# Adding the spectral part through an accumulating DMA, and row modes in single precision on two partition halves

### What does this kernel compute?

```python
# x: (8, 32, 512, 512) float32
Wc = einsum('or,rijc->oijc', proj, coeff_real) + 1j * einsum('or,rijc->oijc', proj, coeff_imag)
x_ft = rfftn(gn(x), axes=(-2, -1))
out_ft[:, :, :32, :32] = einsum('bcij,oijc->boij', x_ft[:, :, :32, :32], Wc)
x1 = x + irfftn(out_ft, s=(512, 512), axes=(-2, -1))
out = x1 + conv5x5(reflect_pad(gn(x1), 2), weight)
```

### Which lines change?

The spectral part is made by two single-precision matmuls per pair, one on each partition half, from a copy of the pair's modes (`staged`) that ScalarE makes. ScalarE scales `area` into SBUF (`spectral`), and a DMA issued by GpSimd adds that to the ring. The row modes are kept in single precision, even rows on partitions 0 to 63 and odd rows on 64 to 127, two channels to a group; the pass `low_rows` is gone. The operands R and Q move from GpSimd to VectorE.

```diff
@@ tensor
 def add(p, back):
-    pe.wait_ge(edge_rows, p.b + 1)
+    pe.wait_ge(is_staged, nth(p) + 1)
     if not isinstance(nth(p), int) or nth(p) - back > 0:
-        pe.wait_ge(x1_ready, nth(p) - back)
+        pe.wait_ge(add_kept, nth(p) - back)
     for j in range(2):
-        for basis, begin in ((cols_hi, True), (cols_lo, False)):
-            last = nc.tensor.matmul(
-                area[1 if p.c % 3 == 2 else 0][:, j],
-                row_modes[:, p.par, :, :, ds(p.i * 12 + 2 * p.c + j, 1)].rearrange(
-                    "p m c q -> p (m c q)"),
-                basis[:], start=begin, stop=not begin)
+        half = slice(64 * j, 64 * j + 64)
+        last = nc.tensor.matmul(
+            area[1 if p.c % 3 == 2 else 0][:, j],
+            staged[half, p.c % 3], cols[half], start=True, stop=True)
     last.then_inc(add_done, 1)
-def rows(b, o, place, bank):
-    pe.wait_ge(one_ready, b * C + o + 1)
-    lhs = y_one[:, place].rearrange("p d m -> p (d m)")
-    nc.tensor.matmul(row_banks[bank], lhs, rows_hi[:], start=True, stop=False)
-    nc.tensor.matmul(row_banks[bank], lhs, rows_lo[:], start=False, stop=True
-                     ).then_inc(rows_done, 1)
+def rows(b, g, place, bank):
+    pe.wait_ge(one_ready, b * GROUPS + g + 1)
+    for n in range(2):
+        lhs = y_one[:, place, n]
+        for basis, begin in ((rows_hi, True), (rows_lo, False)):
+            for j in range(2):
+                last = nc.tensor.matmul(
+                    row_banks[bank][64 * j:64 * j + 64, 2 * Q * n:2 * Q * (n + 1)], lhs,
+                    basis[:, 2 * Q * j:2 * Q * (j + 1)], start=begin, stop=not begin)
+    last.then_inc(rows_done, 1)
@@ scalar
+def stage(p):
+    if not isinstance(nth(p), int) or nth(p) > 2:
+        act.wait_ge(add_done, nth(p) - (1 if isinstance(p.i, int) and p.c < 2 else 2))
+    act.wait_ge(edge_rows, p.b + 1)
+    nc.scalar.copy(staged[:, p.c % 3].rearrange("p (m c) -> p m c", m=KB),
+                   row_modes[:, p.par, :, :, ds(p.i * 6 + p.c, 1)].rearrange("p m c q -> p m (c q)")
+                   ).then_inc(is_staged, 1)
+def keep_add(p):
+    act.wait_ge(add_done, nth(p) + 1)
+    if not isinstance(in_x1(p), int) or in_x1(p) > 0:
+        act.wait_ge(x1_in[area_of(p)], in_x1(p))
+    nc.scalar.activation(spectral[:, area_of(p)], area[area_of(p)][:], ACT.Copy,
+                         scale=cur[:, p.par, ALPHA:ALPHA + 1]).then_inc(add_kept, 1)
 def border(p):
-    act.wait_ge(x1_ready, nth(p) + 1)
+    act.wait_ge(x1_in[area_of(p)], in_x1(p) + 16)
@@ scalar, period
     high(ch, P_, count(v))
     keep_triple(ch, count(v))
+    maybe(border, ch, 6, has_next)
+    maybe(keep_add, ch, 7, has_next)
+    maybe(keep_add, ch, 8, has_next)
+    high(u, R_, count(ch))
     keep_y0(v)
     high(ch, Z_, count(v))
     border 7, border 8
-    high(u, R_, count(ch))
     keep_q(ch)
-    maybe_border(ch, 9, has_next)
     high(u, Q_, count(ch))
     rows (where with_rows)
     high(ch, I_, ...)
+    maybe(keep_add, ch, 9, has_next)
+    for k in range(10, 13):
+        maybe(stage, ch, k, has_next)
@@ gpsimd
+def add_x(p):
+    pool.wait_ge(xl[p.c % CHUNK], loaded(p))
+    pool.wait_ge(add_kept, nth(p) + 1)
+    nc.gpsimd.dma_start(x_ring[:, place(p):place(p) + 2, 1:W + 1], spectral[:, area_of(p)],
+                        accum_op=ALU.add).then_inc(x1_in[area_of(p)], 16)
 def period(ch, with_rows, has_next):
     make_z(ch)
-    make_r(u)
-    make_q(u)
+    for k in (7, 8, 9):
+        add_x(pair(ch, k, has_next))
@@ vector
-def low_rows(b, par, o, bank): ...
-def x1(p):
-    loaded(p)
-    dve.wait_ge(add_done, nth(p) + 1)
-    rows = x_ring[:, place(p):place(p) + 2, 1:W + 1]
-    nc.vector.scalar_tensor_tensor(rows, area[1 if p.c % 3 == 2 else 0][:],
-                                   cur[:, p.par, ALPHA:ALPHA + 1], rows,
-                                   ALU.mult, ALU.add).then_inc(x1_ready, 1)
+def make_r(u): ...   # R operand, as on gpsimd before
+def make_q(u): ...   # Q operand, as on gpsimd before
@@ vector, period
     e(pair 4, pair 5)
-    x1(pair 7), x1(pair 8)
+    make_r(u)
     e(pair 6)
+    make_q(u)
+    low(u, R_)
     low(ch, Z_)
     make_p(u)
-    low(u, R_)
+    low(u, Q_)
-    make_y2(v)
-    x1(pair 9)
     make_i(ch)
-    low(u, Q_)
+    make_y2(v)
     low(ch, I_)
-    low_rows, twice (where with_rows)
```

More of the change, by code:

```diff
@@ L72, in constant_tables @@
     rows = (H // STRIPS * strip + 2 * k - 1 + r) % H
+    rows = rows.reshape(STRIPS, 2, Q // 2, 2).transpose(3, 0, 1, 2)
     ang = 2 * np.pi * k1.reshape(-1, 1) * rows.reshape(1, -1) / H
@@ L404, in _ @@
                 def _(pool):
-                    for n, t in enumerate((proj_all[:], w_group[:], cols_lo[:])):
+                    for n, t in enumerate((proj_all[:], w_group[:])):
                         if n:
@@ L780, in two_conv_layers @@
             center = sb("center", [P, 2, len(CENTERED), 2, 2 * C], F16)
-            row_modes = sb("row_modes", [P, 2, KB, C, Q + 2], F16)
-            y_modes = sb("y_modes", [P, 2, MODES])
+            HALF = Q // 2
+            row_modes = sb("row_modes", [P, 2, KB, C, HALF + 1])
+            y_modes = sb("y_modes", [P, MODES])
             y_src = sb("y_src", [P, M2, 2, KI, 4], F16)
@@ L791, in two_conv_layers @@
             xl = [sem(f"xl{i}") for i in range(CHUNK)]
-            add_done, x1_ready, bordered, e_ready = sem("add_done"), sem("x1_ready"), sem("bordered"), sem("e_ready")
+            add_done, add_kept = sem("add_done"), sem("add_kept")
+            x1_in = [sem(f"x1_in{i}") for i in range(2)]
+            bordered, e_ready = sem("bordered"), sem("e_ready")
             pt_ready = [sem(f"pt_ready{k}") for k in range(PRODUCTS)]
@@ L800, in two_conv_layers @@
             y2_stored = [sem(f"y2_stored{i}") for i in range(2)]
-            y_in = [sem(f"y_in{i}") for i in range(2)]
+            y_in = sem("y_in")
             center_in = [sem(f"center_in{i}") for i in range(2)]
             src_ready, one_ready = sem("src_ready"), sem("one_ready")
-            rows_done, rows_high, rows_low = sem("rows_done"), sem("rows_high"), sem("rows_low")
+            is_staged = sem("is_staged")
+            rows_done, rows_kept = sem("rows_done"), sem("rows_kept")
             moved, edge_rows = sem("moved"), sem("edge_rows")
-            pe_waits, sp_waits = sem("pe_waits"), sem("sp_waits")
+            pe_waits, sp_waits, pool_waits = sem("pe_waits"), sem("sp_waits"), sem("pool_waits")
             SRC = 3
+            GROUPS = C // 2
             xv = x.rearrange("b c (q m) w -> b m c q w", m=2)
@@ L848, in place, with area_of, in_x1, loaded @@
                 return 2 * (p.c % CHUNK)
+            def area_of(p):
+                return 1 if p.c % 3 == 2 else 0
+            def in_x1(p):
+                if area_of(p):
+                    return (p.b * (PAIRS // 3) + p.i * 2 + p.c // 3) * 16
+                return (p.b * (PAIRS - PAIRS // 3) + p.i * 4 + 2 * (p.c // 3) + p.c % 3) * 16
+            def loaded(p):
+                s = p.c % CHUNK
+                per = 64 * ((PAIRS + CHUNK - 1 - s) // CHUNK)
+                extra = {0: 16, 4: 32}.get(s, 0)
+                value = p.b * (per + extra) + p.i * 64 + 64 * (p.c // CHUNK) + 64
+                if s == 0:
+                    value = value + 16
+                if isinstance(p.i, int) and p.c == PAIRS - 1:
+                    value = value + 32
+                return value
             def two(ring, ch, slot):
@@ L970, in sample @@
                         periods(sp, b, par, has_next, one)
-                    for b in range(2):
-                        load_modes(b, b)
+                    load_modes(0)
                     load_center(0, 0)
@@ L977, in _ @@
                         load(pair(first, k))
+                    sp.wait_ge(src_ready, 2)
+                    load_modes(1)
                     for k in range(6, 9):
@@ L1005, in make_z @@
                         make(v, Z_, two(e_ring, v, 2), two(e_ring, v, 0))
-                    def make_q(u):
-                        pool.wait_ge(e_ready, nth(pair(u, 1 if short(u) else 3)) + 1)
-                        make(u, Q_, two(e_ring, u, 2), two(e_ring, u, 1))
+                    def add_x(p):
+                        if p is None:
+                            return
+                        pool.wait_ge(xl[p.c % CHUNK], loaded(p))
+                        pool.sem_inc(pool_waits, 1)
+                        pool.wait_ge(add_kept, nth(p) + 1)
+                        pool.sem_inc(pool_waits, 1)
+                        nc.gpsimd.dma_start(x_ring[:, place(p):place(p) + 2, 1:W + 1], spectral[:, area_of(p)],
+                                            accum_op=ALU.add).then_inc(x1_in[area_of(p)], 16)
                     def period(ch, with_rows, has_next):
-                        v, u = before(ch), after(ch)
+                        v = before(ch)
                         if short(v):
@@ L1017, in period @@
                         make_z(ch)
```

(154 more changed lines are left out.)

66 lines of the change are left out of this document (22 added, 44 removed).

### What did one profiled run look like?

The page is one execution under the profiler, slowest core; times in us unless marked ns, Lnnn a source line. Parts: engine busy times, 40 slices in busy tenths (PEclk is TensorE's granted clock), DMA queues, the critical chain, the costliest instruction groups (busy, mean ns, idle before and its releaser), DMA issues.

```text
span 4724.8 us, 154990 instructions
## 1 busy us (share of the span) xinstructions
PE 4291.9 (91%) x59666; PEld 2402.1 (51%) x59666; DVE 4407.0 (93%) x4548; ACT 2027.7 (43%) x3246; POOL 1244.8 (26%) x535
## 2 busy tenths in 40 slices
PE   7999995379999999899999999999999999999998
PEld 3444444145554555455545554555455545555555
DVE  8898897899999999999999999999999999999998
ACT  1222221245544554455445544554455445544444
POOL 0000000033333333333333333333333333333332
PEclk9998996689999999999999999999999999999999
DMA  9898893245665566556655665566556655565665
GB/s 400 364 395 347 359 396 102 64 109 143 150 147 140 144 150 146 137 143 150 147 141 143 150 147 141 143 150 148 140 144 149 147 138 145 148 150 145 154 155 122
DMA packets 372647, 830.51 MB, mean 176 GB/s; under 512 B 70144, under 2 KB 71424, under 8 KB 339328
## 3 DMA queue, kind: packets, MB, share of 16 engines
q1 hardware_dynamic: 372352, 826.53, 62.2%
HBM read 554.66 MB, written 271.58 MB: 175 GB/s over the span
## 4 chain that ended last, share of the span: by engine, by line
DVE 43%; issue 17%; PE 6%; ACT 5%; SPq 4%; DVEq 2%; POOL 2%; DMA 2%; ACTq 1%; POOLq 0%
DVE e_ring L1333 11%; DVE x_ring L1318 10%; DVE split L1347 5%; PE acc L1048 5%; DVE y L1364 4%; DVE y L1356 4%; ACT split L1173 4%; DVE point L1338 3%; DVE row_modes L1286 3%; SPq L909 2%; POOL point L997 2%; DVE point L1342 1%; DMA x_ring<-x 1%; ACT row_modes L1153 1%; SPq L926 1%
## 5 line engine op out<-in xcount | busy, mean ns | idle before, releaser
L1048 PE MATMUL acc<-split,taps 64*64 64x512 f16 x43104 | 2596.9, 378 | 146.7 <-DVE y L1356 76.4
L1048 PEld LDWEIGHTS acc<-split,taps 64*64 64x64 f16 x43104 | 1437.0, 107 | 1152.8 <-issue 318.4
L1347 DVE SCALAR_TENSOR_TENSOR split<-point,cur,split 128x1032 f16<-128x1032 f32 (+1 forms) x872 | 1159.3, 1334 | 154.2 <-ACT split L1173 153.9
L997 POOL TENSOR_TENSOR point<-e_ring 128x1032 f32<-128x1032 f32 (+1 forms) x352 | 829.3, 2356 | 1636.6 <-DVE split L1347 1628.0
L1173 ACT ACTIVATE split<-point,cur 128x1032 f16<-128x1032 f32 (+1 forms) x872 | 968.5, 1134 | 45.3 <-PE acc L1048 25.3
L997 POOL TENSOR_TENSOR point<-x_ring 128x1032 f32<-128x1032 f32 (+1 forms) x176 | 413.7, 2350 | 1081.3 <-DVE e_ring L1333 864.9
L295 DVE BATCH_NORM_STATS2 bn<-x_pair 128x6 f32<-128x512 f32 x1024 | 620.0, 678 | 67.9 <-DMA x_pair<-x 39.5
L1318 DVE SCALAR_TENSOR_TENSOR x_ring<-area,cur,x_ring 128x1024 f32<-128x1024 f32 x520 | 649.5, 1276 | 16.8 <-DMA x_ring<-x 10.7
L1333 DVE SCALAR_TENSOR_TENSOR e_ring<-x_ring 128x2064 f32<-128x2064 f32 (+2 forms) x353 | 635.0, 1799 | 0.0
L1048 PE MATMUL acc<-split,center 64*64 64x512 f16 x8256 | 604.5, 381 | 0.0
L212 PE MATMUL z_ps<-x_pair,basis_h 128*64 128x512 f32 x2048 | 473.3, 605 | 63.8 <-DMA x_pair<-x 60.0
(11 more groups left out here) (141 smaller groups left out, 2619.1 us busy)
## 6 DMA issues: line engine op xcount, KB each, us to landing
x_ring<-x SPq DMA_DIRECT2D x2056, 128.0 KB, 2.6
x_pair<-x SPq DMA_DIRECT2D x128, 2048.0 KB, 13.6
result<-y SPq DMA_DIRECT2D x2048, 128.0 KB, 2.4
coeff_raw<-coeff_re SPq DMA_DIRECT2D x32, 128.0 KB, 2.8
coeff_raw<-coeff_im SPq DMA_DIRECT2D x32, 128.0 KB, 2.9
x_ring<-x SPq DMA_DIRECT2D x48, 64.0 KB, 2.4
modes_store<-modes_y SPq DMA_DIRECT2D x1, 2048.0 KB, 6.3
y_modes<-modes_store SPq DMA_DIRECT2D x8, 256.0 KB, 2.8
```

Source lines behind the costliest of these rows:

```text
L997: nc.gpsimd.tensor_tensor(point_of(ch, k), a, b, ALU.subtract).then_inc(pt_ready[k], 1)
L1048: last = nc.tensor.matmul(bank[2 * C * c:2 * C * (c + 1), s], lhs, split[rows, k, g_part, c, a:a + W], start=first and a == 0 and n == 0, ...
L1347: nc.vector.scalar_tensor_tensor(half(ch, k, 1), point_of(ch, k), cur[:, ch.par, GAIN:GAIN + 1], half(ch, k, 0), ALU.mult, ALU.subtract).t ...
```

### What were the times without the change?

| | before |
|---|---|
| time, median of 3 runs | 4730.06 us (4727.04 to 4731.52) |
| profiled execution: its own time, and its span | 4726.72 us, 4724.8 us |
| VectorE (DVE) busy | 4407.0 us, 93% |
| TensorE (PE) busy | 4291.9 us, 91% |
| ScalarE (ACT) busy | 2027.7 us, 43% |
| GpSimd (POOL) busy | 1244.8 us, 26% |
| granted TensorE clock, mean | 0.969 |
| largest share of the chain that ended last | DVE 43%, issue 17% |

### Did it help?

Change in run time: +17.5%.

The kernel became slower: 5557.71 us, median of 4 runs (5546.66 to 5580.13), against 4730.79 us (4727.04 to 4747.87) for the kernel before beside it. The ratio is 1.175, with a 95% interval of 1.170 to 1.180.

A forecast was written before the change was run, and what follows sets the result against it. TensorE was to bound the third phase: 16.9 + 2.7 + 0.4 = 20.0 us, with stalls near 20.4 us a period, 1.1 us less, 190 us over 176 periods. Forecast 4540 us, range 4420 to 4930 us; 0.64 for faster, 0.32 for slower.

The forecast's parts named there:

- VectorE stops being the limit (5.2 us less, 2.6 more): Third phase, VectorE: three x1 adds and two low_rows go (5.2 us), two operands come; its period falls by 2.6 us.
- TensorE's period of 20.0 us, with the two partition halves side by side: Third phase, TensorE: products at most 16.9 us, three adds 2.7 us with halves in parallel, rows 0.4 us; 20.0 us.
- the milder rival: Third phase, TensorE: halves don't run side by side, three adds take 2.6 us more, time near 4930 us; no separate chance.
- Some new ones for the DMA's landing, leave a period near 20.4 us: Third phase: fewer VectorE stalls but new waits for landing DMAs; period near 20.4 us, 1.1 us less, 190 us in all.
- The DMA "at the same price per byte" goes to 93% and still fits: Third phase, DMA queue: accumulating transfers add 1.57 MB per period beside 3.1 MB; share rises from 62.2% to 93%.
- The rival "double per byte, about 5500 us": Third phase, DMA: accumulating costs double per byte; share 1.24, period 26 us, time about 5500 us; no separate chance.

### Why was the prediction wrong?

**The main cause.** The kernel takes 5558 us because it replaces a VectorE add of 1.28 us by a DMA that costs twice the DMA time of a copy and lands 6 to 9 us later, and because ScalarE, in its program order, waits for two of these landings one after the other in each period (one turn of the third phase's loop, three pairs of rows): 15.0 of 25.9 us. Both parts are shown by taking them away. With plain copies of the same size in the same order, the sum left out, the kernel took 4866 us (one run), 692 us less. With the sums kept and two border copies of ScalarE moved to the end of its period, behind its part of the last operand, it took 5085 us, 473 us less. With both it took 4792 us (one run), 766 us less; so the two overlap and are not to be added. The price is the larger part. With a quarter of the bytes in the same order, three quarters of the sum left out, the kernel took 4640 us (one run).

**VectorE stops being the limit (5.2 us less, 2.6 more).** This held in direction, but the saving was smaller than the sum: VectorE was busy for 4407.0 us before and 4243.6 us after, 163 us less, where 2.6 us in each of 176 periods would be 458. The 5.2 us are right for the 112 periods that make row modes; the other 64 have no `low_rows` to lose. And after the change the low float16 part of the operand P took 3.23 us while GpSimd made the operand Z beside it; before, it took 1.28 us.

**TensorE's period of 20.0 us, with the two partition halves side by side.** This held for what TensorE needs. With a quarter of the DMA bytes there were periods in which the chain was TensorE's alone, 20.07 us; the mean period of that run was 20.8 us. The adds took 2.98 us (forecast 2.7), the rows 0.56 us (0.4), the products 16.5 us (at most 16.9). So the milder rival, that the halves do not run side by side and the adds take 2.6 us more, did not come. The single-precision half alone, with the adds left to VectorE, took 4617 us against 4724 us beside it.

**"Some new ones for the DMA's landing, leave a period near 20.4 us".** This is the step that failed. It allowed about 0.4 us a period for everything beyond TensorE's own work; the period became 25.9 us, 5.9 us over TensorE's 20.0. ScalarE was judged by its busy time, which did stay low (48%), and the remark that it waits in order for the sum to land was given no price. The loop could have been written down from the diff: eviction of 9, DMA, border 6, evictions 7 and 8, two DMAs, border 8, eviction of Q, next operands, eviction of 9. The page of the kernel before had 128 KB loads landing in 2.6 us, so a landing of 512 KB could not be taken for small: here two in a row took 6.18 and 8.81 us.

**The DMA "at the same price per byte" goes to 93% and still fits.** This failed too. Over the whole run the loads and stores of before cost 62.2% of 4724.8 us for 826.53 MB, 3.56 us per MB, and the accumulating transfers 1641 us for 272.66 MB, 6.02 us per MB. But the first figure has the 2 MB loads of the first phase in it. In the third phase alone the queues read (before from 2000 to 2446 us; after from 2000 to 2500 us, two lines):

```profile
q1 hardware_dynamic: 39213, 64.12, 59.2%
```

```profile
q1 hardware_dynamic: 36160, 59.23, 47.8%
q0 software_dynamic: 15232, 29.36, 35.0%
```

That is 4.12 us per MB for loads and stores before, and 5.96 for the sums, 1.45 times as much. A period with 3.15 MB of the one and 1.57 MB of the other needs by these prices 13.0 us and 9.4 us of the DMA engines, together 22.3 us, more than the 20.4 us that were forecast. From 1000 to 5545 us, the third phase, they were busy for 0.84 of 4545 us, 3820 us; with the border copies late for 0.92 of 4064 us, 3740 us. I estimate from this that even with a perfect order the kernel could not have come much under 4740 to 4820 us, so hardly under the time of before; the forecast of 4540 us leaves that phase 3540 us. The estimate takes a share of 1.00 as full, and is rough, as short stretches read up to 1.09.

The Trainium skill says in "Collectives: The Full Stack", section "The bandwidth ceiling: the fold count and why AG ≠ RS ≠ AR", of the reducing step of a ring that its add in the DMA engines needs two source reads, and that this is why it runs at about half the rate of the step that copies. The trace agrees: 2.03 times the queue time of a plain copy.

**The rival "double per byte, about 5500 us".** Its premise held against a plain copy (2.03 times) but not against the loads and stores that it multiplied (1.45 times), and its sum slipped: 1.24 of 21.51 us is 26.7 us, which gives 5640 us. That its time came so near the measured one is luck in part. It had the DMA engines full all the time; they were 84% busy, full in the longer landing but not between landings, and the same bytes at the same price ran in 5085 us once ScalarE waited for them elsewhere.

### What carries over to other kernels?

When an add moves from an engine to a DMA, write down the loop that closes through the landing, with every in-order engine that waits for it, and price each landing at its full latency, including the transfer issued just ahead of it; here two in series took 15.0 of 25.9 us. Count an accumulating transfer at about twice a copy in DMA time (2.03 times here), and add up that time for the phase before judging the engines that it relieves. Where two changes come together, time each alone: here one gained 107 us and the other lost 940 us.

### What did the runs show of the hardware?

An instruction of VectorE with two SBUF inputs took longer beside one of GpSimd. The kernel after, timeline, VectorE and then GpSimd:

```profile
2219.55 1.28 DVE L1393 SCALAR_TENSOR_TENSOR y<-acc,unscale,triple 128x1024 f32<-128x1024 f32 x1
2221.35 3.23 DVE L1384 SCALAR_TENSOR_TENSOR split<-point,cur,split 128x1032 f16<-128x1032 f32 x1 [0.53 <-ACT split L1213]
```

```profile
2220.64 2.85 POOL L1020 TENSOR_TENSOR point<-e_ring 128x1032 f32<-128x1032 f32 x1
```

Elsewhere in the same period that VectorE instruction took 1.29 us. It ended 1.09 us after GpSimd's (2224.58 against 2223.49 us). In the kernel that has the single-precision row modes but leaves the adds to VectorE it took 2.44 us and again ended 1.09 us after GpSimd's (2239.06 against 2237.97), so it looks as if it got through only once GpSimd had ended (GpSimd's spans are rough). In the kernel before, what VectorE did beside GpSimd read PSUM (x1, evictions, `low_rows`) and kept its length; with `low_rows` gone, VectorE reaches the low part of P while GpSimd still makes Z. The Trainium skill has this in "SBUF — State Buffer", section "Who interferes with whom": a VectorE instruction with two SBUF inputs contends with a GpSimd instruction that reads SBUF. The trace agrees, with 3.23 against 1.29 us.

TensorE also lost clock. After 3.08 us without work, 12 matmuls took 1.50 us, where 12 take 0.84 us at other places, and the granted clock from 2240 to 2242.5 us was half, 1.2 GHz:

```profile
2240.00:2242.50 2.50, 2.50 (x28) 1.27 (x24) 1.92 (x2) 1.03 (x2) 0.00 (x0) 0.50 0.74 189
2242.50:2246.00 3.50, 3.39 (x64) 1.88 (x60) 3.47 (x4) 2.94 (x5) 0.21 (x1) 0.99 0.55 151
```

A similar wait one period earlier, of 2.81 us, was followed by 12 matmuls in 0.84 us, at full clock, so a wait of about 3 us did not take the clock each time. Over the stretch from 1150 to 4400 us the granted clock was 0.99 before, 0.93 after the change, 0.97 with the border copies late and 0.99 with plain copies: it was lower where TensorE waited more. How much of the time the clock itself cost was not separated.

Issuing is not free for GpSimd either: an accumulating DMA held it for 1.20 us or more, 631 us over the run for 520; a plain copy of the same size held it for 0.73 us.
